# The diagonal block of each token tile computed last instead of first, in the causal attention of a fused attention and expert kernel

## The chip, the cores and the metric

The kernel runs on one core of one Trainium2 chip. The metric is device time in microseconds; before the change the median of three runs is 373.05 us (371.77 to 373.25).

## What is computed

Two batches of 1024 tokens with 128 features, all in fp32. With xn = layernorm(x), the result is x + s * silu(f).

- s is the output of two attention layers one after the other, each `x = x + attn(rmsnorm(x, w))` with 16 query heads and 4 key/value heads of 8 features, rope and a norm on q and k. The first ("global") is causal: token i attends to all tokens up to i, `softmax(where(i >= j, q.k / sqrt(8), -1e30)) @ v`. The second ("local") looks back over 32 tokens only.
- f is a mixture of experts on xn: 8 experts, the 4 best by router logits weighted by their softmax, each `down((up + 1) * gate * sigmoid(1.702 * gate))` with clipped gate and up, 256 hidden features.

## The kernel before

A batch has 8 tiles of 128 tokens. The causal attention works in *units* (b, t, kt): the queries of tile t against the keys of tile kt, with kt up to t, so 1 + 2 + ... + 8 = 36 units for each batch and 72 in all. The list UNITS gives their order. Before the change a tile begins with its diagonal unit kt = t and goes on with kt = 0, 1, ..., t - 1. Numbered from 0 in a batch, the diagonal units are 0, 1, 3, 6, 10, 15, 21 and 28; in the second batch 36 is added.

One unit does this:

- TensorE, `scores` (products at L677): four products of keys and queries, one for each key/value head, into two pairs of PSUM banks. Three pairs take turns, so each pair must first be read by an earlier exponential (semaphore s_ex; both waits stand before the first score product). In a diagonal unit eight mask products ahead of them (`hide`, products at L664) write a large negative number over the pairs with key after query, and the scores add to it; the first four come after the first wait, the others after the second.
- ScalarE (L917): two exponentials of 128x1024 from PSUM into P.
- TensorE, `pv` (L690): four products with v, eight instructions, that sum up in one bank over all units of a tile. The first unit of a tile overwrites the bank and must wait until VectorE has copied the last tile's sum out (L1269).

Each engine has its own queue and follows one list of steps written by `schedule()`. Step u of the causal stage holds: scores of unit u + 1, perhaps a step of the output chain of a finished tile, values of unit u - 2, and side work. A chain has three steps: "o turn" (four transposes, L705), "on turn" (two, L715), "out" (the output projection, L725), and VectorE answers each. The side work is all that prepares the other stages: the projections and norms of half a batch ("Q" steps: xT at L615, project0 and project1 at L632, then VectorE steps, then "turn", a transposing DMA on SP's queue at L487 that writes the keys and queries of a tile) and the router ("R" steps; wT0 and wT1 are transposes at L644 with a copy at L1241, and wT1 also stores the weights and, for batch 0, starts two broadcast DMAs on SP). Chain, projections and router share one PSUM bank (SIDE) and hand it on by semaphores.

The planner in `schedule()` fills the steps greedily. It keeps for each step the load that it puts on TensorE and VectorE in hundredths of a microsecond: a step whose scores are a diagonal unit starts with MASKED = 60 on TensorE, and a step after a tile's last values starts with EVACUATED = 69 on VectorE. A side step goes in only where its own load keeps the sum under TENSOR_ROOM = 90 and VECTOR_ROOM = 225. "o turn" of a tile may come from three steps after its last unit. Both marks are computed from UNITS and ENDS, the last unit of each tile.

Scores of a tile's first unit wait for the DMA that transposed that tile (`s_turn[t]`), and the values of its first unit for the copy of the bank (`s_o`). After unit 71 follow the experts (gate and up products at L816, silu at L945, down at L844) with the local attention between them. TensorE's last step of the causal stage is followed by the experts' first products in the same queue.

Of the kernel before, what the change touches and what calls it, by code (L numbers as in the profile page):

```python
# [18 lines left out]
B, S, D = 2, 1024, 128  # L19
T = S // 128  # L20
# [25 lines left out]
FIRST_LOCAL, SECOND_LOCAL = 14, 72  # L46
PAIR_HALVES = 14

UNITS = [(b, t, kt) for b in range(B) for t in range(T) for kt in [t] + list(range(t))]
NU, NG = len(UNITS), len(UNITS) // B  # L50
ENDS = {u: UNITS[u][0] * T + UNITS[u][1] for u in range(NU) if u + 1 == NU or UNITS[u + 1][:2] != UNITS[u][:2]}

# [26 lines left out]
def schedule():  # L79
# [37 lines left out]
    chain = {}  # L117
    tensor = [MASKED if u + 1 < NU and UNITS[u + 1][1] == UNITS[u + 1][2] else 0 for u in range(len(between))]
    vector = [EVACUATED if u - 2 in ENDS else 0 for u in range(len(between))]
# [100 lines left out]
def gated_attention_moe_kernel(nc, hidden, n1, n2, g_wq, g_kvd, g_ku, g_vu, g_wo, l_wq, l_wk, l_wv, l_wo,  # L220
# [8 lines left out]
    with ctx:  # L229
# [303 lines left out]
        def _(pe):  # L533
# [113 lines left out]
            def scores(u):  # L647

                b, t, kt = UNITS[u]
                if u == 0:  # L650
                    pe.wait_ge(s_pev, 2)
                    pe.wait_ge(s_lgs, 2)
                    pe.wait_ge(s_zero, 7)
                if u == 1:
                    pe.wait_ge(s_te, NW)
                banks = [PAIR[(2 * u + c // 2) % 3][:, (c % 2) * 512:(c % 2 + 1) * 512] for c in range(KVH)]

                def hide(c, g):

                    r = c % 2  # L660
                    rows, columns = slice(64 * r, 64 * r + 64), slice(64 * g, 64 * g + 64)
                    keys = hides if g == r else (later, sooner)[r]
                    queries = query[rows, :].rearrange("p (o q) -> p o q", o=1).to_broadcast([64, J, 64])
                    nc.tensor.matmul(banks[c].rearrange("p (j q) -> p j q", j=J)[:, :, columns], keys[rows, :], queries,  # L664
                                     start=g == 0, stop=False, skip_group_check=True)

                for part in range(2):
                    if 2 * u + part > 2:
                        pe.wait_ge(s_ex, 2 * u + part - 2)
                    if kt == t:  # L670
                        for g in range(2):
                            hide(2 * part, g)
                            hide(2 * part + 1, g)
                if kt == t:
                    pe.wait_ge(s_turn[t], 16 * (b + 1))
                for c in range(KVH):
                    last = nc.tensor.matmul(banks[c], kT[32 * c:32 * c + 32, b, kt * 128:(kt + 1) * 128],  # L677
                                            qT[32 * c:32 * c + 32, b, :, t * 128:(t + 1) * 128], start=kt != t, stop=True, skip_group_check=True)
                    if c % 2 == 1:
                        last.then_inc(s_sc, 1)  # L680

            def pv(u):
                b, t, kt = UNITS[u]
                p = b * T + t
                first = kt == t
                if first and p >= 1:
                    pe.wait_ge(s_o, p)
                pe.wait_ge(s_ex, 2 * u + 2)
                for c in range(KVH):
                    last = nc.tensor.matmul(OB[32 * c:32 * c + 32, :], v[:, b, kt, c, :], P[:, u % 4, c * 512:(c + 1) * 512],  # L690
                                            start=first, stop=u in ENDS)
                last.then_inc(s_pv, 1)
# [35 lines left out]
            def global_step(u):  # L728

                if u + 1 < NU:  # L730
                    scores(u + 1)
                if u in CHAIN:
                    stage, p = CHAIN[u]
                    (o_transpose, on_transpose, project_out)[stage](p, u)

            def values_step(u):
                if u - 2 >= 0:
                    pv(u - 2)
# [638 lines left out]
```

## Time and profile before

| | |
|---|---|
| median of 3 runs | 373.05 us |
| the profiled execution | 372.88 us |
| its span | 371.1 us |
| TensorE busy | 347.2 us (94%) |
| VectorE busy | 296.2 us (80%) |
| ScalarE busy | 243.4 us (66%) |
| mean granted clock of TensorE | 0.991 of full speed |

Busy times are sums over the whole span, and the kernel has stages with different limits. The exponentials of the causal stage are ScalarE's costliest group; the experts follow from 172 us on. Row numbers such as L917 are lines of the kernel. In a timeline a row merges neighbouring instructions of one line; x14 is their number, the first column where they start and the second how long the stretch is. The text in square brackets is how long the engine had stood idle before, and what released it.

### The profile page before, as it was taken

How to read it: one execution, taken by the hardware profiler on the slowest of the kernel's cores; microseconds unless marked ns; L12 is line 12 of the kernel's file. 1: busy time of each engine (PE TensorE's matmuls, PEld its weight loads, DVE VectorE, ACT ScalarE, POOL GpSimd, SP SyncE). 2: the span in 40 equal slices, each digit the busy share in tenths (PEclk: the TensorE clock that was granted, in tenths of full speed). 3: DMA queues.
4: the chain of work that ended last, by engine and by line, in shares of the span. 5: the costliest groups of instructions: out<-in, count | busy, mean ns of one | idle time of the engine just before them, and what ended most of it. 6: DMA issues, size and time to landing. Idle time of an engine off the chain costs nothing.

```text
span 371.1 us, 6169 instructions
## 1 busy us (share of the span) xinstructions
PE 347.2 (94%) x2197; PEld 156.4 (42%) x2197; DVE 296.2 (80%) x715; ACT 243.4 (66%) x306; POOL 11.4 (3%) x30
## 2 busy tenths in 40 slices
PE   7879899999999999989999899999999999999994
PEld 2543233223233333313555454644445555545552
DVE  5885986877874776785999998799996997859874
ACT  1788988999988999996264363644537364452731
POOL 8400000000000000000000000000000000000000
PEclk9997999999999999999999999999999999999999
DMA  5950270003002013068213043021032620301000
GB/s 149 308 130 0 34 265 4 0 2 72 0 20 55 0 32 56 2 162 145 23 10 113 19 76 106 3 83 31 19 69 15 199 84 3 113 0 30 1 2 28
DMA packets 54430, 22.84 MB, mean 62 GB/s; under 512 B 40128, under 2 KB 50032, under 8 KB 54144
## 3 DMA queue, kind: packets, MB, share of 16 engines
q1 hardware_dynamic: 54400, 22.44, 24.7%
q8 instruction: 18, 0.29, 0.3%
q14 instruction: 12, 0.10, 0.1%
HBM read 13.16 MB, written 1.11 MB: 38 GB/s over the span
## 4 chain that ended last, share of the span: by engine, by line
PE 72%; DVE 16%; ACT 6%; issue 4%; POOL 0%; DVEq 0%; ACTq 0%; POOLq 0%
PE ps L816 18%; PE ps L690 13%; PE ps L844 12%; PE ps L677 5%; ACT P L917 5%; PE ps L632 3%; PE ps L776 3%; PE ps L664 2%; PE ps L705 2%; DVE P L1299 2%; DVE P L1308 2%; PE ps L757 2%; PE ps L558 2%; PE ps L759 2%; PE ps L725 1%
## 5 line engine op out<-in xcount | busy, mean ns | idle before, releaser
L917 ACT ACTIVATE P<-ps 128x1024 f32<-128x1024 f32 x144 | 134.9, 1043 | 8.6 <-PE ps L677 8.3
L945 ACT ACTIVATE P<-ps,gub 128x512 f32<-128x512 f32 x64 | 44.0, 687 | 61.7 <-PE ps L816 58.3
L690 PE MATMUL ps<-P,v 128*32 128x512 f32 x576 | 76.4, 605 | 0.6 <-DVE oT L1269 0.4
L844 PE MATMUL ps<-P,dnT 128*128 128x512 f32 x128 | 65.5, 595 | 0.0
L1299 DVE TENSOR_SCALAR P<-ps,gub 128x512 f32<-128x512 f32 x64 | 47.7, 746 | 12.6 <-PE ps L816 12.5
L816 PE MATMUL ps<-xh,guh 128*128 128x512 f16 x128 | 48.7, 381 | 1.7 <-DVE P L1299 1.6
L816 PE MATMUL ps<-xl,guh 128*128 128x512 f16 x128 | 48.5, 379 | 0.0
L816 PE MATMUL ps<-xh,gul 128*128 128x512 f16 x128 | 48.5, 379 | 0.0
L1308 DVE SCALAR_TENSOR_TENSOR P<-P,wb 128x512 f32<-128x512 f32 x64 | 43.8, 684 | 3.3 <-ACT P L945 3.0
L1311 DVE SCALAR_TENSOR_TENSOR P<-P 128x512 f32<-128x512 f32 x64 | 44.3, 692 | 2.2
L677 PE MATMUL ps<-qkT 32*128 32x512 f16 x288 | 29.1, 392 | 6.2 <-ACT P L917 6.1
L677 PEld LDWEIGHTS ps<-qkT 32*128 32x128 f16 x288 | 8.0, 91 | 57.0 <-ACT P L917 53.1
L844 PEld LDWEIGHTS ps<-P,dnT 128*128 128x128 f32 x128 | 23.9, 190 | 12.2 <-issue 3.5
L816 PEld LDWEIGHTS ps<-xh,guh 128*128 128x128 f16 x128 | 12.5, 98 | 20.6 <-issue 8.9
L935 ACT ACTIVATE oT<-ps 128x512 f32<-128x512 f32 x8 | 4.8, 597 | 22.4 <-PE ps L781 22.4
L816 PEld LDWEIGHTS ps<-xh,gul 128*128 128x128 f16 x128 | 12.5, 98 | 15.1
L928 ACT ACTIVATE P<-ps 128x512 f32<-128x512 f32 x32 | 17.4, 594 | 2.2 <-PE ps L759 2.1
L816 PEld LDWEIGHTS ps<-xl,guh 128*128 128x128 f16 x128 | 12.5, 98 | 14.7 <-issue 9.5
L690 PEld LDWEIGHTS ps<-P,v 128*32 128x32 f32 x576 | 11.6, 108 | 16.0 <-issue 10.7
L1269 DVE COPY oT<-ps 128x512 f32<-128x512 f32 x16 | 11.0, 691 | 7.2 <-PE ps L690 7.2
L757 PE MATMUL ps<-outside,far 128*128 128x256 f16 x64 | 15.3, 275 | 0.6 <-ACT P L928 0.6
L759 PE MATMUL ps<-qkT,kz 128*128 128x256 f16 x64 | 15.3, 273 | 0.0
(157 smaller groups left out, 417.5 us busy)
## 6 DMA issues: line engine op xcount, KB each, us to landing
wb<-combine_rows SPq DMA_DIRECT2D x8, 1024.0 KB, 5.8
P<-_L_ffn_gate_up_proj_dram SPq DMA_DIRECT2D x4, 512.0 KB, 6.8
vb<-kz SPq DMA_DIRECT2D x2, 1024.0 KB, 5.6
xs<-in_L_attn_hidden_dram SPq DMA_DIRECT2D x4, 256.0 KB, 3.7
P<-in_L_ffn_down_proj_dram SPq DMA_DIRECT2D x1, 1024.0 KB
qkT<-stk SPq DMA_TRANSPOSE x32, 2.5
kz<-qkT SPq DMA_DIRECT2D x16, 32.0 KB, 2.0
vb<-v SPq DMA_DIRECT2D x32, 9.0 KB, 1.9
```

The source lines that it names most:

```text
L677: last = nc.tensor.matmul(banks[c], kT[32 * c:32 * c + 32, b, kt * 128:(kt + 1) * 128], qT[32 * c:32 * c + 32, b, :, t * 128:(t + 1) * 128 ...
L690: last = nc.tensor.matmul(OB[32 * c:32 * c + 32, :], v[:, b, kt, c, :], P[:, u % 4, c * 512:(c + 1) * 512], start=first, stop=u in ENDS)
L757: nc.tensor.matmul(s[:, i * J * QW:(i + 1) * J * QW], far[:, :], band, start=True, stop=False)
L759: last = nc.tensor.matmul(s[:, i * J * QW:(i + 1) * J * QW], kz[:, b, 4 * t + 2 * half + i, :], qT[:, b, :, at:at + QW], start=False, stop ...
L816: last = nc.tensor.matmul(RING[m % 3], w[:, 4 * e + quarter, :], src[:, b, x0:x0 + CH], start=(w, src) == (guh, xh), stop=w is gul)
L844: nc.tensor.matmul(Y, dnT[:, r, :], up[:, m % 4, :], start=False, stop=r == E * IT - 1).then_inc(s_dn, 1)
L917: nc.scalar.activation(P[:, u % 4, part * 1024:(part + 1) * 1024], PAIR[(2 * u + part) % 3], ACT.Exp, scale=EXP_SCALE).then_inc(s_ex, 1)
L928: nc.scalar.activation(local_p(lt)[:, 2 * half:2 * half + 2, :, :].rearrange("p a j q -> p (a j q)"), LS[n % 2], ACT.Exp, scale=EXP_SCALE) ...
L945: nc.scalar.activation(act_in[:, n % 4, :], RING[(2 * n) % 3], ACT.Silu, scale=ALPHA / ACC, bias=gub[:, e, i:i + 1]).then_inc(s_gs, 1)
L1299: nc.vector.tensor_scalar(up[:, n % 4, :], RING[(2 * n + 1) % 3], gub[:, e, IT + i:IT + i + 1], ACC * (1.0 + LIMIT), ALU.add, ALU.min).the ...
L1308: nc.vector.scalar_tensor_tensor(a, a, SILU_MAX, wb[:, r // IT, :], ALU.min, ALU.mult).then_inc(s_gw_, 1)
L1311: nc.vector.scalar_tensor_tensor(up[:, m % 4, :], up[:, m % 4, :], ACC * (1.0 - LIMIT), a, ALU.max, ALU.mult).then_inc(s_a, 1)
```

## The change

The order of units in a tile becomes kt = 0, 1, ..., t, with the diagonal unit at the end. In a batch the diagonal units are then 0, 2, 5, 9, 14, 20, 27 and 35. Two conditions follow: the scores wait for the transposed tile, and the values take over the output bank, at kt = 0 instead of kt = t, which is again the first unit of the tile. Mask products stay with the diagonal unit. Nothing in the planner's code changes, but its marks are computed from UNITS and ENDS, so it fills the steps anew.

```diff
-UNITS = [(b, t, kt) for b in range(B) for t in range(T) for kt in [t] + list(range(t))]
+UNITS = [(b, t, kt) for b in range(B) for t in range(T) for kt in range(t + 1)]
...
             def scores(u):
...
-                if kt == t:
+                if kt == 0:
                     pe.wait_ge(s_turn[t], 16 * (b + 1))
...
             def pv(u):
...
-                first = kt == t
+                first = kt == 0
                 if first and p >= 1:
                     pe.wait_ge(s_o, p)
```

## Rows read from the trace of the kernel before

**Rows 1.** The page: its header, and the costliest group of instructions.

```profile
span 371.1 us, 6169 instructions
...
L917 ACT ACTIVATE P<-ps 128x1024 f32<-128x1024 f32 x144 | 134.9, 1043 | 8.6 <-PE ps L677 8.3
```

**Rows 2.** Timeline of ScalarE in the causal stage: start, length, instruction, [idle before, releaser].

```profile
33.15 12.94 ACT L917 ACTIVATE P<-ps 128x1024 f32<-128x1024 f32 x14 [1.53 <-PE ps L677]
47.54 9.27 ACT L917 ACTIVATE P<-ps 128x1024 f32<-128x1024 f32 x10 [1.46 <-PE ps L677]
57.30 3.77 ACT L917 ACTIVATE P<-ps 128x1024 f32<-128x1024 f32 x4 [0.48 <-PE ps L677]
...
81.63 5.68 ACT L917 ACTIVATE P<-ps 128x1024 f32<-128x1024 f32 x6
...
87.69 16.87 ACT L917 ACTIVATE P<-ps 128x1024 f32<-128x1024 f32 x18
...
111.51 5.71 ACT L917 ACTIVATE P<-ps 128x1024 f32<-128x1024 f32 x6 [1.12 <-PE ps L677]
...
155.44 11.15 ACT L917 ACTIVATE P<-ps 128x1024 f32<-128x1024 f32 x12 [0.43 <-PE ps L677]
```

**Rows 3.** Timeline of TensorE (PE, PEld) around two diagonal units.

```profile
37.47 0.81 PE L664 MATMUL ps<-yT 64*128 64x256 f16 x8
37.88 0.12 PEld L664 LDWEIGHTS ps<-yT 64*128 64x128 f16 x4 [0.30 <-ACT P L917]
...
54.74 0.66 PE L705 MATMUL ps<-k,oT 128*128 128x128 f32 x4
...
56.32 0.33 PEld L664 LDWEIGHTS ps<-yT 64*128 64x128 f16 x8 [0.84 <-ACT P L917]
56.32 0.61 PE L664 MATMUL ps<-yT 64*128 64x256 f16 x8
...
56.87 0.40 PE L677 MATMUL ps<-qkT 32*128 32x512 f16 x4
```

**Rows 4.** Timeline of the stage's start, and the landing of the DMA issued at 42.75.

```profile
29.90 1.70 PE L632 MATMUL ps<-wproj_g,xT 128*128 128x200 f32 x4 [0.25 <-DVE v L1149]
31.53 1.03 PE L664 MATMUL ps<-yT 64*128 64x256 f16 x8
...
34.32 0.69 DVE L1269 COPY oT<-ps 128x512 f32<-128x512 f32 x1 [0.72 <-PE ps L690]
...
42.75 1.20 SPq L487 DMA_TRANSPOSE qkT<-stk  x1
DMA to landing us min/median/max: 4.1/4.1/4.1
...
44.97 0.66 PE L705 MATMUL ps<-k,oT 128*128 128x128 f32 x4 [1.02 <-DVE on L1247]
```

**Rows 5.** Timeline at the router's first transposes of batch 0.

```profile
102.28 0.60 PE L644 MATMUL ps<-k,cw 128*8 128x128 f32 x4
...
102.99 0.68 DVE L1241 COPY wT<-ps 8x512 f32<-8x512 f32 x1 [1.83 <-PE ps L644]
```

**Rows 6.** Timeline of TensorE at the end of the causal stage.

```profile
167.78 0.40 PE L677 MATMUL ps<-qkT 32*128 32x512 f16 x4 [0.58 <-ACT P L917]
...
168.11 2.78 PE L690 MATMUL ps<-P,v 128*32 128x512 f32 x24
...
170.82 0.60 PE L644 MATMUL ps<-k,cw 128*8 128x128 f32 x4
...
172.35 0.39 PE L816 MATMUL ps<-xh,guh 128*128 128x512 f16 x1
```

**Rows 7.** A timeline row; windows: PE, PEld, DVE, ACT, POOL busy, granted clock, DMA.

```profile
25.63 0.63 PE L615 MATMUL ps<-k,x 128*128 128x128 f32 x4 [1.88 <-DVE gub L1066]
...
28.00:30.00 2.00, 1.75 (x9) 0.78 (x7) 0.70 (x3) 1.79 (x3) 0.00 (x0) 0.50 0.00 0
...
34.00:36.00 2.00, 1.57 (x16) 0.29 (x12) 1.68 (x3) 2.00 (x4) 0.00 (x0) 1.00 0.00 0
```

## The prediction

> **What bounds the kernel now.** I read the page's header and its costliest group first [rows 1]: 144 exponentials (L917) fill 134.9 us of a 371.1 us span, and ScalarE idles only 8.6 us ahead of them, 8.3 of these for a score product (L677). They run from about 24 to 170 us, which is the causal stage, the only one that the change touches directly. The timeline of ScalarE in that stage [rows 2] gives each pause its place. Two exponentials make one unit, units come in the order of UNITS, and so the counts in the rows number them: the 14 from 33.15 us are units 3 to 9, the 10 from 47.54 us are units 10 to 14. Inside a group an exponential starts every 12.94/14 = 0.924 us, so one unit costs 1.85 us and nothing else in the stage matters but the pauses ahead of groups.
>
> Nearly every long pause sits on a diagonal unit: 1.53 us at unit 3, 1.46 at unit 10, 0.48 at unit 15, 1.12 at unit 42 [rows 2], and four more between 0.43 and 0.57 us at units 46, 51, 57, 64 and one of 0.51 at unit 21 of the same kind. Two diagonal units have none: 6 lies inside the group from 33.15 us, and 28 inside the group of six from 81.63 us.
>
> TensorE's rows say why [rows 3]. A diagonal unit's scores need eight mask products (L664) first, 0.61 us in all. At 37.47 us TensorE had no side work in the step before and was waiting already: the first four mask products ran before the second exponential was released (the weight load at 37.88 us waits 0.30 us again in the middle), so about half of the 0.6 us was free and ScalarE saw no pause. At 56.32 us the step before held a transpose of 0.66 us (54.74 us), all eight ran after the release (0.84 us wait, then 0.61 us), and ScalarE paused 0.48 us. So my rule, with step u meaning the scores of unit u+1 and the values of unit u-2: **a diagonal unit costs about 0.5 us of ScalarE where the step before its mask products carries a product of the side work, and nothing where it doesn't.** Checked against the planner's steps before: units 15, 21, 46, 51, 57, 64 have a chain step there and pay, 6, 28, 36 and 37 have none and don't (36 and 37 lie inside the eighteen from 87.69 us, units 30 to 38).
>
> **The change part by part.** The number of units, mask products, score and value products and exponentials is the same (16 diagonals either way). The waits for a tile's transposed parts and for the emptied output bank move from the diagonal block to block 0, so they stay at the first unit of a tile, the same unit number as before. What moves is the mask products, from unit 0, 1, 3, 6, 10, 15, 21, 28 of a batch to unit 0, 2, 5, 9, 14, 20, 27, 35, and the side work that the planner puts around them. I worked the planner's rules through of its constants: most side steps near a diagonal shift one step earlier with it, so the pattern and the 0.5 us repeat. Units 14, 20, 44, 50, 56, 63 replace 15, 21, 46, 51, 57, 64 one for one (for 44 the side steps are projections 41 and 42 and the chain's third step in 43, shifted by one). These terms are nothing; the ones that differ:
>
> A. Start, units 1 to 10. Unit 1 loses its masks, unit 2 gains them, unit 3 loses them. At the low clock of that stretch eight take 1.03 us, at 31.53 us [rows 4], and they stood between the second projection (1.70 us) and scores 3, ahead of the pause of 1.53 us. In the new order the projection's wait for VectorE (0.25 us of idle at 29.90) hides part of unit 2's masks; unit 3 comes 1.03 - 0.25, about 0.7 us, earlier. That lead is kept only if it passes unit 10. Unit 9 is now diagonal behind a chain step: 0.5 us. The chain step that waited 1.02 us for VectorE at 44.97 us moves from step 8 to step 9, so that the 1.46 us at unit 10 should go; but unit 10 is the first of tile 4 and needs its transposed parts. That DMA is issued at 42.75 us and lands 4.1 us later, 46.85 [rows 4], and scores 10 then need about 0.5 us to release ScalarE: 47.4 against 47.54 before. So the old stall hid the DMA, and the DMA is late next. It is issued behind a gap-free run of VectorE that begins at 34.32 us after 0.72 us of idle for the first value product; that product is 0.5 us or more earlier now, so the issue may come 0 to 0.5 us earlier. Value: -0.4 us (the 0.14 us plus half of that 0.5); bounds -0.9 and +0.1.
>
> B. Unit 27 in the place of 28. Step 26 holds the masks now and step 25 the output projection of tile 5; before, step 27 held them and step 26 was free. By the rule +0.5 us, the size of the 0.48 us row, as the six exponentials from 81.63 us had no pause; bounds 0 (cover as at 37.47) and +0.6 (all eight).
>
> C. Unit 41 in the place of 42 (1.12 us at 111.51 us). The same two side steps stand before it, but the VectorE steps (split and copies of the third projection) stay where they were while the chain moves, and of the 1.12 us some 0.6 is more than the masks cost by the rule: two side steps one after the other, and waits of them for VectorE. I can't part the two. Value -0.15, near no change as the side steps are the same; bounds -0.6 and +0.2.
>
> D. The planner moves the router's last transpose of batch 0 from step 64, where it cost nothing (no pause in the group from 155.44 us), to step 47, in between chain steps that use the same side bank. The nearest rows: transposes 0.60 us, copy 0.68 us [rows 5]. The output projection in step 48 must wait for the copy, behind it in TensorE's queue stand the values of that step and the masks of unit 49. ScalarE's slack per unit takes part of it. Value +0.3; bounds 0 and +0.8 (the copy in full and a bit of the transposes). Its DMAs (the store and two broadcasts) move ahead of the turn of step 52 on SP's queue; nothing in the stage waits for that turn, so 0, and the turn of step 67 loses a neighbour, 0 too.
>
> E. The stage's last unit is now a diagonal. TensorE waited 0.58 us for ScalarE before the last scores at 167.78 us [rows 6], so the first half of the masks is free and the second costs 0.3 us. From there TensorE is back to back: three value products of 24 instructions in 2.78 us, the transpose, the last values, 172.35 us. So it goes straight into the end. Value +0.3; bounds 0 and +0.55.
>
> F. The router's two transposes of batch 1 come at steps 71 and 72 instead of 73 and 74. One of them ran ahead of the experts (170.82 us), the other between their first products, each with a VectorE copy. Both queues keep the same work, only its place changes: 0; bounds -0.6 (a transpose and its copy in idle time) and +0.2.
>
> Sum: -0.4 + 0.5 - 0.15 + 0.3 + 0.3 + 0 = +0.55 us. The profiled execution took 372.88 us (371.1 span and 1.8 around it), so 373.4; the median of the runs, 373.05, is 0.2 lower, inside their spread. I say 373.5. All lower bounds together give -2.1 (370.8), all upper ones +2.25 (375.1).
>
> **A rule weighed.** The only half-clock stretch of the stage is at 28 to 30 us (granted 0.50, the 1.2 GHz level), after TensorE had idled 1.88 us at 25.63 us, and by 34 us it is full again [rows 7]. The Trainium skill, TensorE: Matmul & The Clock Gate, section "Why this matters for your kernels", says that idle gaps between bursts bring the low clock back and only sustained work lifts it. It speaks against this change: masks leave units 1 and 3 in just that stretch and only one set comes in. By it the low clock could stay longer; by the rows, the idle ahead of it is the same in both orders and TensorE's waits at 29 to 30 us are filled rather than opened, so I leave the sum alone and make it a rival.
>
> **The rivals.**
> 1. Slower: a pause at every diagonal. If what hid the masks at units 6, 28, 36, 37 was luck and not the empty step, units 5, 35, 36 pay 0.5 us each (+1.5), the last unit its full 0.55 (+0.25), and term D its 0.8 (+0.5): 0.55 + 2.25 = +2.8, 375.7 us. For it: the cover seen at 37.47 us is a split by 0.30 us, no more than that. Against: four of four uncharged cases before. It decides once two of these units show a pause of 0.4 us.
> 2. The low clock lasts on. At it masks take 1.03 instead of 0.61 us, a factor of 1.7. Scores (0.40 us [rows 3]) and values (2.78/3 = 0.93 [rows 6]) grow from 1.33 to 2.26 us against ScalarE's 1.85: +0.4 a unit, and a chain step of 0.66 us adds 1.1 more where one stands. Three more units with one such step: 3 x 0.4 + 1.1 = +2.3 over no change, less the cover of a projection's wait (0.25): +2.05, so 374.9 us. Against: the reasons above.
> 3. Faster: the stalls at the start dissolve wholly (-0.9), C gives 0.6, B, D and E are covered, F gives 0.6: -2.1, 370.8 us. For it: 1.53 + 1.46 + 1.12 us are the three largest pauses and each has a part that is not the masks. Against: the landing at 46.85 us.
>
> **How the numbers follow.** Forecast 0.70, rival 1 0.10, rival 2 0.06, rival 3 0.14. What this kernel's measurement can tell from no change is about 0.5%, 1.87 us: 371.2 to 374.9. Rival 3 ends just under that edge, about two thirds of it count as faster (0.10 with a little of the forecast); most of rival 1, half of rival 2 and the forecast's upper tail are slower, 0.14; the same, 0.76. The range runs from 371.5 to 375.2: below it most of rival 3, above it most of rival 1.
>
> **What would show it.** Pauses ahead of L917 of about 0.5 us at units 9, 14, 20, 27, 50, 56, 63, none at 5, 35, 36; unit 10 released by the DMA of tile 4 and at 46.9 to 47.5 us; no 1 us wait of the transposes (L705) on VectorE; a wait of the output projection for the router's copy near 124 us; the experts' first product at about 172.9 us. Wrong: a total outside 371.2 to 374.9, a pause at 5, 35 or 36, a granted clock below 1 after 36 us, or a change of over 1 us after the experts begin, where I count nothing.

## The result

The changed kernel takes 374.14 us (median of nine, 373.92 to 374.95) against 371.77 us for the kernel before in the same runs: a ratio of 1.0053, interval 1.0038 to 1.0067. It is slower by about 2 us (2.0 by the ratio, 2.4 between the medians), just over half a percent. The profiled execution took 373.92 us with a span of 372.2 us, 1.1 us more than the one of before.

The page of the changed kernel, the header and the group of the exponentials, to be laid beside [rows 1]:

```profile
span 372.2 us, 6169 instructions
...
L917 ACT ACTIVATE P<-ps 128x1024 f32<-128x1024 f32 x144 | 134.9, 1043 | 8.0 <-PE ps L677 7.6
```

The number of instructions is the same, and ScalarE's idle time ahead of the exponentials even fell from 8.6 to 8.0 us. Read alone, this line says "nothing happened". Where the time is shows only in the timeline of ScalarE in the causal stage (start, length, instruction, [idle before, releaser]), the counterpart of [rows 2]:

```profile
24.80 1.94 ACT L917 ACTIVATE P<-ps 128x1024 f32<-128x1024 f32 x2
...
28.58 14.76 ACT L917 ACTIVATE P<-ps 128x1024 f32<-128x1024 f32 x16
43.62 1.94 ACT L917 ACTIVATE P<-ps 128x1024 f32<-128x1024 f32 x2 [0.28 <-PE ps L677]
46.16 5.68 ACT L917 ACTIVATE P<-ps 128x1024 f32<-128x1024 f32 x6 [0.60 <-PE ps L677]
52.15 1.94 ACT L917 ACTIVATE P<-ps 128x1024 f32<-128x1024 f32 x2 [0.31 <-PE ps L677]
54.55 5.61 ACT L917 ACTIVATE P<-ps 128x1024 f32<-128x1024 f32 x6 [0.46 <-PE ps L677]
...
67.78 12.94 ACT L917 ACTIVATE P<-ps 128x1024 f32<-128x1024 f32 x14 [0.57 <-PE ps L677]
...
81.09 3.77 ACT L917 ACTIVATE P<-ps 128x1024 f32<-128x1024 f32 x4 [0.24 <-PE ps L677]
...
91.60 11.14 ACT L917 ACTIVATE P<-ps 128x1024 f32<-128x1024 f32 x12 [0.59 <-PE ps L677]
...
109.86 5.67 ACT L917 ACTIVATE P<-ps 128x1024 f32<-128x1024 f32 x6 [1.08 <-PE ps L677]
...
118.26 7.44 ACT L917 ACTIVATE P<-ps 128x1024 f32<-128x1024 f32 x8 [0.57 <-PE ps L677]
125.86 1.94 ACT L917 ACTIVATE P<-ps 128x1024 f32<-128x1024 f32 x2 [0.16 <-PE ps L677]
128.97 11.11 ACT L917 ACTIVATE P<-ps 128x1024 f32<-128x1024 f32 x12 [1.18 <-PE ps L677]
140.49 9.45 ACT L917 ACTIVATE P<-ps 128x1024 f32<-128x1024 f32 x10 [0.41 <-PE ps L677]
...
154.31 3.77 ACT L917 ACTIVATE P<-ps 128x1024 f32<-128x1024 f32 x4 [0.30 <-PE ps L677]
```

Counted as in the prediction, the pauses are at units 9, 10, 13, 14, 20, 27, 32, 41, 45, 49, 50, 56 and 63 (the smaller ones at 19, 38, 44 and 61 are left out). Units 32 and 13 are no diagonals, and neither had a pause before.

The two traces can't be subtracted as wholes, since the half-clock stretch of TensorE that [rows 7] shows is missing in this one, and the first exponential is 1.02 us later (24.80 against 23.78 us). Cut at starts of exponentials, and at the first product of the experts (173.94 against 172.35 us), they compare so:

| stretch | before | after | difference |
|---|---|---|---|
| start to first exponential | 23.78 | 24.80 | +1.02 |
| first exponential to unit 10 | 23.76 | 21.36 | -2.40 |
| unit 10 to unit 32 | 43.97 | 45.44 | +1.47 |
| unit 32 to unit 65 | 65.75 | 66.49 | +0.74 |
| unit 65 to the experts | 15.09 | 15.85 | +0.76 |
| experts to the end | 198.75 | 198.26 | -0.49 |

The first two rows hold the accident of the clock (last section). The other four, +2.48 us, come from the change.

The stretch from unit 10 to the end lies behind that accident in every trace, and so it compares the kernels more cleanly than the timed medians do. It takes 323.5 us in the kernel before (the same within 0.1 us in all three traces of it) and 326.0 us in the changed one; the experiments are given by it too.

### The profile page after: what moved, and what is told of

It reads as the page before. It is cut to its first block, busy times and chain, and to the rows that moved or that the text cites. A ratio compares the mean times of both kernels' runs of the same rounds, so it can differ in the third digit from the quotient of the medians.

```text
span 372.2 us, 6169 instructions
## 1 busy us (share of the span) xinstructions
PE 345.9 (93%) x2197; PEld 155.1 (42%) x2197; DVE 296.3 (80%) x715; ACT 243.6 (65%) x306; POOL 11.4 (3%) x30
## 3 DMA queue, kind: packets, MB, share of 16 engines
q1 hardware_dynamic: 54400, 22.44, 23.5%
## 4 chain that ended last, share of the span: by engine, by line
PE 69%; DVE 18%; ACT 6%; issue 5%; POOL 0%; DVEq 0%; POOLq 0%
PE ps L816 18%; PE ps L690 12%; PE ps L844 12%; ACT P L917 5%; PE ps L677 5%; PE ps L776 3%; PE ps L632 3%; DVE P L1299 2%; PE ps L664 2%; DVE P L1308 2%; PE ps L558 2%; PE ps L705 2%; PE ps L757 2%; PE ps L759 2%; DVE oT L1269 1%
```

## The experiments

Each was timed against the kernel before on the same chip. "Marks" are the planner's MASKED entries.

**e0_before_again**: the kernel before, unchanged.

> The kernel before, unchanged, for a second trace of it. The profiled execution that the prediction was summed against took 372.88 us, with a half-clock stretch of TensorE from about 27 to 33 us, and the nine runs now fall into 371.3 to 372.0 (six) and 372.95 to 373.25 (three). Theory 1 (the half clock is an accident of some executions of before, worth about 1.3 us): a ratio of 1.000, and if its trace has no half clock, its time is 371.3 to 372.0 and its first experts' product comes 1 us or so earlier than the 172.35 us of the first trace. Theory 2 (the half clock costs nothing, as unit 10 waits for its DMA anyway): a trace without it still ends at 371.1 us of span.

372.36 us median of twelve, ratio 1.0007 (0.9993 to 1.0021). Its executions, like those of before, lie in two groups, 371.37 to 371.91 and 372.81 to 373.13 us. The trace fell into the second group and repeats that of before within 0.1 us, half-clock stretch and all. So the kernel's own number is about 371.8, and the profiled execution against which the prediction summed was one of the longer ones. **e11_before_look** is one more trace of the same kernel.

> The kernel before once more, for a trace without the half-clock stretch of 27 to 33 us. If it comes without one: no pause at unit 3, the first exponential about 1 us later than 23.8 us, a span of 369.4 to 370.1 us, and 21.7 us from the first exponential to unit 10 as in e2_steps_only.

It came out as 373.07 us, again with the stretch (granted 0.50 from 28 to 32 us) and 1.52 us of pause at unit 3. There is no trace of before at full clock. The nearest is e2_steps_only, whose trace has no half-clock stretch and the same unit order; but it differs ahead of unit 10, as its planner puts the chain step of tile 1 in step 9 and not in step 8.

The two traces also settle a term of the prediction. The DMA of tile 4, which took 4.1 us to land in the first trace, took 2.4 us in each of these, and unit 10 still began at 47.50 and 47.70 us. The late landing was an accident of one execution, and unit 10 did not wait for it.

**e1_order_only**: new order, old places of the side steps.

```diff
-    tensor = [MASKED if u + 1 < NU and UNITS[u + 1][1] == UNITS[u + 1][2] else 0 ...
+    MARKS = [(b, t, kt) for b in range(B) for t in range(T) for kt in [t] + list(range(t))]
+    tensor = [MASKED if u + 1 < NU and MARKS[u + 1][1] == MARKS[u + 1][2] else 0 ...
```

> The new unit order, but the planner keeps the marks of the old one, so that every side step stays in the step where it was before the change; only units and mask products move. Theory A (the loss of 2.4 us comes from the side steps that the planner moved, the router's transposes above all): at most 0.7 us slower than before, 371.8 to 372.5. Theory B (it comes from the masks' new places and the last unit's masks in the end of the stage): 2 us or more slower, 373.5 to 374.5, as masks now meet chain steps in the same step (8, 19, 44, 49, 55, 62), perhaps even slower than after.

372.63 us, ratio 1.0026 (1.0016 to 1.0037): +1.0 us, between the two theories. From unit 10 to the end it takes 324.3 us, 0.8 more than before.

**e2_steps_only**: old order, with the side steps where the planner puts them after the change (the mirror image of that edit).

> The old unit order with the side steps where the planner puts them after the change. Theory A (the moved side steps cost): slower than before by 1.5 us or more, 373.2 or above. Theory B (the masks' places cost): not clear of before by more than 1 us, 371.7 to 372.7; masks now meet chain steps in steps 9, 14, 20, 45, 50, 63.

371.79 us, ratio 0.9998 (0.9984 to 1.0012). The moved side steps alone cost nothing in sum, so theory A as I had put it falls. But the sum hides two halves. ScalarE's timeline in this kernel:

```profile
46.33 13.20 ACT L918 ACTIVATE P<-ps 128x1024 f32<-128x1024 f32 x14 [1.38 <-PE ps L678]
...
64.85 15.01 ACT L918 ACTIVATE P<-ps 128x1024 f32<-128x1024 f32 x16 [0.26 <-PE ps L678]
...
90.55 16.91 ACT L918 ACTIVATE P<-ps 128x1024 f32<-128x1024 f32 x18 [0.59 <-PE ps L678]
...
127.20 20.74 ACT L918 ACTIVATE P<-ps 128x1024 f32<-128x1024 f32 x22 [0.64 <-PE ps L678]
```

Units 10 to 16, 19 to 26 and 50 to 60 run through without a pause at the diagonals 15, 21, 51 and 57, and 64 (in a group that is not shown) has none either: the 2.47 us that these five cost in the kernel before (0.48, 0.51, 0.54, 0.51, 0.43) are gone. In the new places the step before the masks is free, and the chain step, where there is one, stands in the masks' own step. That is the prediction's rule, and at these five places it held in a kernel for which it was not made. The price stands beside it: 0.59 us at unit 32 and 0.28 and 0.64 at 49 and 50, none of them there before.

The rule has an exception in the same trace. Unit 46 pauses 0.49 us although no side product stands in the step before its masks. There the value products themselves wait for VectorE's copy of the output bank, and the masks come behind them:

```profile
116.62 1.06 PE L691 MATMUL ps<-P,v 128*32 128x512 f32 x8 [0.49 <-DVE oT L1270]
117.61 0.61 PE L665 MATMUL ps<-yT 64*128 64x256 f16 x8
```

Unit 10, with the chain step of step 8 gone, still pauses 1.38 us, again behind value products that waited for that copy (1.47 us). So masks are hidden only if the step before leaves TensorE waiting for ScalarE; a wait for VectorE in it costs as much as a side product.

**e3_router_late**: the changed kernel with the router where it was.

```diff
+                if k == "wT1" and n == 0:
+                    return u >= 64
```

> The changed kernel, but the router's last transposes of batch 0 may not come before step 64, which is where they were before the change; the planner then also puts the router steps of batch 1 back to their old places (67 to 74). All else as after. Terms D and F of the prediction put +0.3 and 0 on these moves, together +0.3. Theory A (the trace of after: 1.18 us of pause at unit 50 where 0.54 was before, and the second transposes now ahead of the experts, which start 1.6 us later): 1.0 to 1.6 us faster than after, 372.6 to 373.2. Theory B (they are cheap, other places cost): within 0.4 us of after, 373.7 to 374.3.

373.51 us, ratio 1.0042 (1.0028 to 1.0055), so 0.6 us faster than the changed kernel, between the theories and twice what the prediction gave to D and F. But all five executions of it had a lower mean clock (0.989 to 0.992) than any of the changed kernel (0.995 to 0.998). From unit 10 to the end, behind that, its trace takes 324.8 us against 326.0: 1.26 us, as theory A says. In its trace unit 49 has no pause and unit 50 one of 0.34 us, where the changed kernel has 0.16 and 1.18: 1.0 us there. What the trace of the changed kernel shows at that step (TensorE and VectorE, with idle time in front and its releaser):

```profile
124.40 0.42 DVE L1253 COPY onT<-ps 128x256 f32<-128x256 f32 x1
124.89 0.31 PEld L644 LDWEIGHTS ps<-k,cw 128*8 128x8 f32 x4 [0.84 <-DVE onT L1253]
124.89 0.60 PE L644 MATMUL ps<-k,cw 128*8 128x128 f32 x4
...
125.64 0.67 DVE L1241 COPY wT<-ps 8x512 f32<-8x512 f32 x1
...
126.36 0.71 PE L725 MATMUL ps<-wo_g,onT 128*128 128x128 f32 x4 [0.54 <-DVE wT L1241]
127.00 1.06 PE L690 MATMUL ps<-P,v 128*32 128x512 f32 x8
...
128.00 0.61 PE L664 MATMUL ps<-yT 64*128 64x256 f16 x8
```

The router's transposes (L644) work on the side bank between two chain steps, so the bank is handed over twice in two steps, and VectorE copies the output bank (0.69 us at 125.03) between. The projection stands still 0.54 us, the values behind it start late, and the masks of unit 50 come right on top.

**e4_turn_later**: e3 with the first chain step of tile 6 one step later.

```diff
-                return u >= end + 3 if k == "o turn" else True
+                return u >= end + (4 if n == 6 else 3) if k == "o turn" else True
```

> The kernel e3_router_late (new unit order, router late), but the first chain step of tile 6 of batch 0 comes in step 31 and not in step 30, right behind the tile's last values (two router steps and a norm of VectorE move by one to five steps with it). Theory A (that chain step waits for the copy of the output bank, TensorE idle 0.58 us, and this is the pause of 0.59 us at unit 32 in the new kernel, which the kernel before did not have): that pause is gone, 0.4 to 0.6 us faster than e3_router_late's 373.5. Theory B (such waits are taken back later by slack): within 0.2 us of it.

372.96 us, ratio 1.0021 (1.0007 to 1.0035): 0.55 us faster than e3 (0.54 from unit 10 to the end), and the pause at unit 32 is gone. Theory A. In the trace of the changed kernel the cause can be read off:

```profile
88.78 0.69 DVE L1269 COPY oT<-ps 128x512 f32<-128x512 f32 x1 [0.25 <-PE ps L690]
...
89.61 0.63 PE L705 MATMUL ps<-k,oT 128*128 128x128 f32 x4 [0.58 <-DVE oT L1269]
90.17 1.06 PE L690 MATMUL ps<-P,v 128*32 128x512 f32 x8
```

The planner allows the chain three steps after a tile's last unit, which is the step right behind its last values. The copy takes 0.69 us and the chain waits 0.58 of it, after a projection in the step before has used up all slack. Before, this step was taken by the second half of a projection (project1 of Q 3), and the chain came one later.

So the 2.50 us that the changed kernel loses from unit 10 on part into three: 1.26 go with the router's step (e3), 0.54 with this chain step (e4), and 0.70 are left.

**e5_clear_before_new** and **e6_clear_before_old**: the mark one step ahead of the masks' step, router late; the first with the new unit order, the second with the old one.

```diff
-    tensor = [MASKED if u + 1 < NU and UNITS[u + 1][1] == UNITS[u + 1][2] else 0 ...
+    tensor = [MASKED if u + 2 < NU and UNITS[u + 2][1] == UNITS[u + 2][2] else 0 ...
```

> The new unit order; the planner's mark of 60 on TensorE is put one step ahead of the masks' step, so that the step before the masks is kept free of side products and the masks' own step may hold one; the router's last transposes of batch 0 stay at step 64 as before. Theory A (what costs 0.5 us at a diagonal is a side product in the step before it; in the kernel with the new steps but the old unit order, units 15, 21, 51, 57 and 64 had no pause, and there just this was the case): pauses at units 14, 20, 27, 45, 50, 56, 63 gone or under 0.2 us, 2 to 2.5 us faster than e3_router_late's 373.5, so 371.0 to 371.7. Theory B (pauses only move): 373 or more.

375.10 us, ratio 1.0078 (1.0059 to 1.0098), the slowest of all. Theory A names the right cause and still gives the wrong time. The pauses at 20, 27, 45, 56 and 63 are gone, as it says, but those at 14 (0.42 us) and 50 (0.34) stayed. At 14 it is e2's exception again: the step before is free, but its value products wait 0.49 us for the copy of the bank. And others came:

```profile
111.06 1.94 ACT L919 ACTIVATE P<-ps 128x1024 f32<-128x1024 f32 x2 [0.34 <-PE ps L679]
113.86 1.94 ACT L919 ACTIVATE P<-ps 128x1024 f32<-128x1024 f32 x2 [0.86 <-PE ps L679]
...
135.98 1.94 ACT L919 ACTIVATE P<-ps 128x1024 f32<-128x1024 f32 x2 [0.47 <-PE ps L679]
138.46 6.71 ACT L919 ACTIVATE P<-ps 128x1024 f32<-128x1024 f32 x7 [0.54 <-PE ps L679]
```

Units 42 and 43 stand behind a step with masks, a chain step and four transposes at once and two projections after it; units 54 and 55 behind the router's other transposes, which the planner now put between two chain steps (TensorE there waits 0.44 us for the router's copy, the pattern of step 47 again). The greedy filling takes each freed step for something else.

> The old unit order, again with the mark one step ahead of the masks' step and the router late. Theory A: against e2_steps_only (371.8) only the router's step 47 and the last two transposes go back, worth 0.4 to 0.9 us, and the half-microsecond pauses of before at 15, 21, 51, 57, 64 are gone: 370.9 to 371.4, faster than before. Theory B (only moved): 371.6 to 372.2, no different from before.

370.41 us, ratio 0.9957 (0.9941 to 0.9974): 0.43% faster than before, as theory A said, and the best median of the kernels that keep the masks. From unit 10 to unit 71 it takes 119.6 us where before takes 120.9. The pauses at 32 (0.59 us) and 46 (0.48) are as in e2.

**e7_after_no_masks** and **e8_before_no_masks**: the changed kernel and the one before, each without the mask products.

> The changed kernel without the mask products (the causal mask within a diagonal block is left out), all else as after. Theory A (masks behind side steps make the pauses; two others, at 32 and 50, are waits for VectorE): 3.0 to 4.5 us faster than after, 369.6 to 371.1, and the pause at unit 32 (0.59 us) stays. If the unit order in itself cost anything, a kernel of before without masks would be faster than this one by the same 2 us; if it is masks against side steps, by 1 us or less (router and unit 32).

> The kernel before without its mask products (the causal mask within a diagonal block is left out). Its partner, the changed kernel without masks, took 370.8. Theory A (the order of the units costs nothing in itself; without masks what is left of the change is the router's step 47 and the chain step of tile 6): 0.8 to 1.3 us faster than the partner, 369.5 to 370.0. Theory B (masks in their new places make up the whole loss): the same as the partner, 370.5 to 371.

370.76 us, ratio 0.9962 (0.9946 to 0.9978), and 368.27 us, ratio 0.9901 (0.9883 to 0.9920). By the medians the masks together are worth 3.4 us in the one and 3.6 in the other, and the two kernels are 2.5 us apart without a single mask. Theory B falls: the masks' places do not make the whole loss. Theory A gave 0.8 to 1.3 us. Part of the rest is the clock. Windows of the changed kernel without masks (TensorE, weight loads, VectorE, ScalarE, GpSimd busy, then the granted clock):

```profile
34.00:36.00 2.00, 1.73 (x12) 0.20 (x8) 1.96 (x4) 1.53 (x3) 0.00 (x0) 0.50 0.00 0
36.00:38.00 2.00, 1.85 (x16) 0.27 (x13) 1.59 (x3) 1.56 (x3) 0.00 (x0) 0.94 0.00 0
```

Here the half clock stays until past 36 us, with 0.47 and 0.43 us of pause at units 4 and 5; the other had 0.77 granted in 32 to 34 us and 1.00 after. The fastest executions of each, 369.43 and 368.05 us, are 1.4 us apart, near what theory A says. Behind the accident, from unit 10 to the end, the traces take 321.9 and 320.4 us: 1.5 us of the 2.5 are left without masks, and 1.0 goes with them. In the trace the pauses from unit 11 on sum to 3.1 us in the one (0.59 at unit 32 and 0.28 and 0.64 at 49 and 50 among them) and 2.0 in the other.

**e9_best_old**: e6 with e4's edit.

> The old unit order, the planner's mark one step ahead of the masks, the router late (e6_clear_before_old, 370.4), and the first chain step of tile 6 in step 31 in place of 30. Theory A (the stall of 0.59 us at unit 32 is that step's wait for the bank's copy): 0.4 to 0.6 us faster than e6, 369.8 to 370.0. Theory B: within 0.2 us of 370.4.

370.69 us, ratio 0.9958 (0.9943 to 0.9974), no faster than e6. In the trace the pause at unit 32 is gone and the time from the first exponential to the experts is 145.34 us against e6's 145.98, the 0.6 us expected. The timed executions lie in two groups, 369.58 to 370.33 and 371.04 to 371.33, where e6's were 370.17 to 370.73. Whether e9's timed median would be better than e6's with more executions stays open.

**e10_vector_free**: e4 with VectorE's small steps taken from in front of the second output projection.

```diff
+            if n == 2 and k == "std":
+                return u >= 12
```

> e4_turn_later (new order, 373.0) with VectorE's chain of small steps for the third projection (std, norm) put off from steps 9 and 10 to 12 and 13; the router's comparison and maximum fill 9 and 10. Theory A (the pause of 0.31 us at unit 13, which before had not, is the output projection of step 11 waiting for VectorE's copy behind that chain): that pause is gone, 0.3 to 0.4 us faster than e4_turn_later, 372.6. Theory B (the time returns at unit 14 to 20): 372.9 to 373.1 and a longer pause at 14.

373.17 us, ratio 1.0021 (1.0008 to 1.0035), e4's time. The pause at unit 13 is gone (unit 13 comes 0.13 us over the usual 1.85 after 12, not 0.42), so its cause is shown; but unit 17, which waits for the third projection's transposed tokens by way of VectorE, is later by 0.66 us. Theory B: time that is taken off one wait for VectorE is asked back at a later one.

## Why the prediction was right and wrong

The total (373.5, range 371.5 to 375.2) held the measured 374.14, while the likeliest outcome that I named, no change beyond half a percent, was missed by a hair when it is taken by the ratio. That the total came so near is luck, as two errors offset each other: the base, 372.88 us, was 1.1 us over the kernel's usual 371.8, and the change was given +0.55 us where the ratio says +2.0. Two slips in the working changed nothing: the upper bounds add up to +2.45 us and not +2.25 (F's +0.2 was left out), and the diagonal that takes over from 46 is unit 45, not 44. By its terms, each measured as the time between exponentials over the usual 1.85 us a unit:

| term | forecast | measured | |
|---|---|---|---|
| A, start to unit 10 | -0.4 | about 0 | an estimate, see below |
| B, unit 27 for 28 | +0.5 | +0.43 | |
| C, unit 41 for 42 | -0.15 | +0.1 | inside its bounds |
| D, router in step 47 | +0.3 | +0.9 | over its upper bound of 0.8 |
| E, masks of the last unit | +0.3 | +0.2 | e1, which moves no router step |
| F, last transposes | 0 | +0.2 | +0.7 ahead of the experts, -0.5 after |
| unit 32 | none | +0.5 | not in the sum |
| unit 13 | none | +0.4 | not in the sum |

The measured column adds up to +2.7 us. It counts the large places alone, while all stretches behind unit 10 together are +2.5 us. For D and F together e3 gives 1.26 us. A has no direct measurement, since no trace of before is at full clock. An estimate: executions of before at a mean clock of 1.0 had spans of 369.5 to 370.0 us; less the 323.5 us from unit 10 to the end, unit 10 begins at 46.0 to 46.5 us, and in the changed kernel at 46.16. So A lies between -0.3 and +0.2 us.

**What held.** The rule on diagonals, for this change. Units 14, 20, 45, 50, 56 and 63 took the pauses of 15, 21, 46, 51, 57 and 64 over, units 5, 35 and 36 had none, and e2 and e5 showed the rule from the other side, by freeing the step before. What the rule lacks is the wait of the value products for VectorE (46 in e2, 14 in e5). Rival 1 (a pause at every diagonal) is out, and rival 3 (faster) with it. Of the other signs, the output projection's wait for the router's copy came (0.54 us at 126.36), while unit 10 came at 46.16 us and not at 46.9 to 47.5, and the experts at 173.94 and not at 172.9, of which 1.02 us is the later first exponential.

**Wrong in cause: term A.** I had unit 10 wait for its DMA, which took 4.1 us to land [rows 4]. In e0 and e11, the same kernel, it took 2.4 us, and unit 10 came no sooner. In the changed kernel that DMA was issued at 41.91 us, as early as I had hoped, and landed 2.6 us later, 44.5 us, over a microsecond before it was needed. What held unit 10 was VectorE. I had written that the 1.02 us wait of the transposes for it [rows 4] would go. It turned into a wait of the values; the changed kernel's issue, landing and the two products:

```profile
41.91 1.54 SPq L487 DMA_TRANSPOSE qkT<-stk  x1
DMA to landing us min/median/max: 2.6/2.6/2.6
...
44.73 1.07 PE L690 MATMUL ps<-P,v 128*32 128x512 f32 x8 [1.15 <-DVE oT L1269]
...
45.73 0.40 PE L677 MATMUL ps<-qkT 32*128 32x512 f16 x4
```

VectorE was behind, and whoever asked it first waited. In e2, which has masks at unit 10 and no chain step before them, it was again the values (1.47 us). That the pause at unit 13, shown by e10 to be a wait for VectorE, is the same debt is my reading and not shown.

**The step that failed** in the sum is the sentence "most side steps near a diagonal shift one step earlier with it, so the pattern and the 0.5 us repeat". I listed the moved steps and asked of each only whether it stood before a mask. I did not ask what it now stood behind. A tile's last values stay where they were (its last unit has the same number in both orders), while the chain and the projections move against them. That gave the first chain step of tile 6 a place right behind them (unit 32, +0.5, shown by e4), while the +0.4 at unit 13 is a wait for VectorE (e10). The sum held neither, and each is the kind of wait that the question "whom does this instruction wait for" asks for.

**D was mis-sized.** I priced the transposes and their copy and let ScalarE's slack take part. With a bank that has to be handed over twice there is no slack: the stall of 0.54 us, the transposes' 0.60 us and the masks behind them are all in the path, 0.9 us more at units 49 and 50 than the diagonal 51 cost before.

**Rival 2** (a longer half clock) did not happen: the trace after has none, and e3, with the new order and a stretch, was back at 1.00 in 32 to 34 us, where before had 0.66. Its mechanism is not shown either. The stretch lasted longer in e7, which takes the masks out, but e8 takes them out too and had 0.77 in 32 to 34 us, and e6, with the old order and all its masks, had 1.00 there. These are single traces, and the length follows neither the order nor the masks in them.

**What stays open.** The two halves (e1 and e2: +1.0 and 0 us by the ratios, +0.8 and -0.1 from unit 10 on) do not add up to the whole (+2.0 and +2.5). The reading that fits is that the new steps' gain in e2 comes from masks that stand one behind a cleared step, which is lost when the masks move with them. The order's own part is 0.7 to 0.8 us on two ways: e1 has it with the old places of the side steps, e4 with the router and tile 6 put back. The unit times place it mostly at units 13 and 27, but no run removes the pause at 27 without others coming, and in e10 the gain at 13 was lost again at 17.

## What to carry to other kernels

When a planner refills a list, check each moved step twice: what stands behind it, and what it itself waits for in its new place, the step that hands a bank or a buffer over above all. A reserve must stand where it works; here the planner kept room in the step that holds the masks, where the step before decides whether they are hidden. Putting the mark one step ahead gave 0.43% with the old unit order (e6), while with the new order it lost 0.4% (e5 against e3). A pause that goes away ahead of a busy engine is no gain until the next wait for that engine has been looked at.

## What the runs showed of the hardware

One kernel has two times 1.3 us apart (e0), and the traces point to the clock of TensorE at two places. The warm-up products at the start (L558) in the trace of before, and in that of the changed kernel (weight loads, one for each product):

```profile
5.62 0.15 PEld L558 LDWEIGHTS ps<-kz 128*128 128x128 f16 x1 [0.28 <-issue]
6.05 0.98 PEld L558 LDWEIGHTS ps<-kz 128*128 128x128 f16 x5 [0.28 <-issue]
```

```profile
7.32 0.15 PEld L558 LDWEIGHTS ps<-kz 128*128 128x128 f16 x1 [0.28 <-issue]
7.75 0.15 PEld L558 LDWEIGHTS ps<-kz 128*128 128x128 f16 x1 [0.28 <-issue]
```

They come every 0.43 us at first. Before, five of them follow within 0.98 us from 6.05 us on; in the changed kernel they still come every 0.43 us at 7.75 us, and the first exponential is 1.02 us late. This trace has full clock at 26 to 34 us, where the other drops to half (granted 0.50, 1.2 GHz) after the same idle time of TensorE of 1.9 us. The code up to the warm-up and to that idle time is the same, and the first exponential of the other kernels' traces lies anywhere from 23.5 to 24.9 us. The Trainium skill, TensorE: Matmul & The Clock Gate, section "Part 1: The HAM clock gate (the "warmup" mystery)", says that the moment at which the clock rises varies from run to run of one kernel; the traces agree, with 1.02 us at the start. All traces whose first exponential came at 24.5 us or before (23.5 to 24.3) had the stretch at half clock, and the three in which it came later (24.6 to 24.9) had none. What follows for reading: a single trace of this kernel carries about 1 us of such accident, which is half of what was to be explained here, so stretches were compared between cuts that lie beyond it.
